# One written order of work for each engine, six banks without fixed roles, rings of buffers, and weights that stay resident

**Profile.** The page is one execution under the profiler, slowest core; times in us unless marked ns, Lnnn a source line. Parts: engine busy times, 40 slices in busy tenths (PEclk is TensorE's granted clock), DMA queues, the critical chain, the costliest instruction groups (busy, mean ns, idle before and its releaser), DMA issues.

```text
span 560.6 us, 11962 instructions
## 1 busy us (share of the span) xinstructions
PE 460.6 (82%) x4446; PEld 337.3 (60%) x4446; DVE 265.6 (47%) x706; ACT 244.4 (44%) x537; POOL 232.4 (41%) x382
## 2 busy tenths in 40 slices
PE   0557688787988989998878877988888988989996
PEld 0533456465756657676656645756556655669885
DVE  0523724554756556553564465655456555511112
ACT  0122232444465555554543534555455554575220
POOL 5242525763746353445555438454223324052000
PEclk9985877798999999998998898999899999999999
DMA  8733612423343433355223313335331222000001
GB/s 209 174 99 93 167 38 65 121 57 100 86 119 110 105 107 84 93 175 130 73 63 84 97 28 103 105 102 143 102 110 45 63 65 68 18 4 1 18 17 34
DMA packets 74787, 48.71 MB, mean 87 GB/s; under 512 B 38968, under 2 KB 71696, under 8 KB 74728
## 3 DMA queue, kind: packets, MB, share of 16 engines
q1 hardware_dynamic: 64580, 37.82, 26.2%
q10 hardware_dynamic: 10148, 10.11, 6.2%
HBM read 17.27 MB, written 0.93 MB: 32 GB/s over the span
## 4 chain that ended last, share of the span: by engine, by line
PE 59%; DVE 15%; DMA 8%; POOL 6%; issue 6%; SPq 3%; ACT 2%; ACTq 0%; POOLq 0%; DVEq 0%
PE bank L575 9%; DVE nmax L943 9%; PE bank L581 7%; PE bank L526 7%; DMA q_stack<-nm_t 6%; PE bank L481 6%; PE bank L500 5%; PE bank L645 5%; PE bank L598 5%; PE bank L635 4%; PE bank L547 3%; PE bank L535 2%; POOL x_norm L1151 2%; SPq L883 1%; DVE ctx_norm L1042 1%
## 5 line engine op out<-in xcount | busy, mean ns | idle before, releaser
L943 DVE TENSOR_REDUCE nmax<-bank 112x1 f32<-112x375 f32 x256 | 127.7, 541 | 139.3 <-PE bank L500 139.2
L713 ACT ACTIVATE prob<-bank 125x448 f32<-125x448 f32 (+1 forms) x224 | 119.7, 543 | 122.3 <-PE bank L481 113.4
L500 PE MATMUL bank<-k_stack,q_stack 96*128 96x375 bf16 x256 | 73.7, 339 | 17.8 <-DVE nmax L943 8.6
L481 PE MATMUL bank<-q_stack,k_stack 99*128 99x112 bf16 x768 | 70.7, 218 | 16.2 <-DMA q_stack<-nm_t 13.4
L481 PEld LDWEIGHTS bank<-q_stack,k_stack 99*128 99x128 bf16 x768 | 49.7, 100 | 39.6 <-DMA q_stack<-nm_t 17.1
L575 PE MATMUL bank<-ctx_t,wkv 128*128 128x375 f32 x128 | 59.4, 597 | 2.8 <-ACT ctx_t L734 1.8
L500 PEld LDWEIGHTS bank<-k_stack,q_stack 96*128 96x128 bf16 x256 | 25.3, 101 | 55.3 <-DVE nmax L943 34.9
L1145 POOL TENSOR_SCALAR x_veps<-x_mv 112x1 f32<-112x1 f32 x32 | 7.3, 229 | 108.6 <-DVE x_mv L937 108.1
L581 PE MATMUL bank<-wkv,ctx_t 128*125 128x256 f32 x192 | 51.3, 406 | 0.0
L526 PE MATMUL bank<-prob,v_tokens 125*17 125x112 f32 x1536 | 51.1, 267 | 0.1
L1156 POOL CAST k_parts<-k_rest 128x375 bf16<-128x375 f32 x32 | 15.9, 497 | 81.7 <-DVE k_rest L993 81.7
(11 more groups left out here) (114 smaller groups left out, 734.2 us busy)
## 6 DMA issues: line engine op xcount, KB each, us to landing
k_stack<-k_parts SPq DMA_DIRECT2D x192, 93.8 KB, 2.2
q_stack<-job_part SPq DMA_DIRECT2D x144, 56.0 KB, 2.0
ctx_tokens<-in_ctx_dram ACTq DMA_DIRECT2D x14, 375.0 KB
k_self_stack<-job_part SPq DMA_DIRECT2D x48, 56.0 KB, 2.5
late_space<-in_L_xcond_mlp_w_dram ACTq DMA_DIRECT2D x2, 1024.0 KB, 5.8
late_space<-in_L_xcond_ada_w_dram SPq DMA_DIRECT2D x1, 1536.0 KB, 6.2
gate_self<-gate_rows SPq DMA_DIRECT2D x8, 112.0 KB, 3.2
k_self_stack<-gate_rows SPq DMA_DIRECT2D x1, 896.0 KB, 6.1
```

The lines of the kernel that those rows point to most:

```text
L481: last = pe.matmul(sh.score_t[n % 2][:, j * T:(j + 1) * T], keys, sh.q_all[:, b, o:o + T], start=True, stop=True)
L500: last = pe.matmul(bank[:, 0:L], sh.q_all[0:DEEP, b, place(k) * T:place(k) * T + P], sh.k_st[i % 2][0:DEEP, k, 0:L], start=True, stop=True)
L713: act.activation(sh.prob[n % NPROB][0:rows, :], sh.score_t[n % 2][0:rows, 0:GH * T], ACT.Exp, scale=SCALE).then_inc(sg.exp_done, 1)
L943: dve.tensor_reduce(sh.nmax[i % 2][:, place(k):place(k) + 1], sh.score[n % 2][0:T, 0:L], AX_X, ALU.max, negate=True).then_inc(sg.max_done, 1)
```

**Timings so far.**

| | before |
|---|---|
| median of 3 executions | 560.78 us |
| lowest and highest | 558.12 and 564.99 us |
| the profiled execution's span | 560.6 us |
| TensorE matmuls busy | 460.6 us (82%) |
| VectorE busy | 265.6 us (47%) |
| ScalarE busy | 244.4 us (44%) |
| GpSimd busy | 232.4 us (41%) |
| chain that ended last, share of TensorE / VectorE / DMA | 59% / 15% / 8% |
| bytes moved by DMA | 48.71 MB |

**Reference program.**

```python
# first layer
xq, xkv = _ada_ln(x_q, t_vec, Wss_q, bss_q), _ada_ln(x_kv, t_vec, Wss_kv, bss_kv)
q, (k, v) = heads(xq @ Wq + bq), heads(xkv @ Wkv + bkv)
x = x_q + softmax(q @ k.T / sqrt(16)) @ v @ Wp + bp
# second block: adaptive parameters m from silu(mod) @ ada_w + ada_b
h = layer_norm(x) * (1 + scale_msa) + shift_msa
x = x + (mha(*split(h @ qkv_w + qkv_b)) @ self_o_w + self_o_b) * gate_msa
h = layer_norm(x, norm2_g, norm2_b)
x = x + mha(h @ q_w + q_b, *split(context @ kv_w + kv_b)) @ cross_o_w + cross_o_b
h = layer_norm(x) * (1 + scale_mlp) + shift_mlp
x = x + (gelu(h @ mlp_w1 + mlp_b1) @ mlp_w2 + mlp_b2) * gate_mlp
```

**Patch.** The grid of steps and its tables are gone. Each engine has a list of its own, written out in full (`PE_ORDER`, `DVE_ORDER`, `ACT_ORDER`, `POOL_ORDER`, `SP_ORDER`): a letter for the kind of work, the attention or batch, a part, and on TensorE after `@` the bank. F are first scores and their maxima, C the maxima's split, N their transposition, S a unit of transposed scores with its exponential, P a group of value products, 1, 2 and 3 the end of an attention, T, K, V, X, Q, Z, W the transpositions and projections, H, G, M, A, B the preparation, D and E the MLP. Two banks stay with the transposed scores; the six others are used by any work, each with a counter of its own. Buffers form rings: four key stacks in place of two, three value buffers in place of two, five query slots and five self-attention slots in place of eight each, three normalised-token and three context buffers in place of two. Weights of the first and the last layer have separate space. The value products go in groups of three units (two in a self attention) that wait once. The biases arrive as 11 loads of contiguous rows and are transposed by TensorE, ahead of them the conditioning vector arrives; the first exponential no longer stands behind all small loads on ScalarE. The keys of an attention are stacked by 6 DMAs in place of 12, the transposed maxima are loaded by SyncE in place of ScalarE, and so are nearly all other loads.

```diff
+N_KST, N_V, N_Q, N_SELF, N_PROB, N_XT, N_CTX, N_GATE, N_BANK = 4, 3, 5, 3, 6, 3, 3, 2, 6
...
+SEQ = [0, 1, 2, 3, 4, 5, 6, 7, 8, 9, 10, 11, 12, 13, 14, 15, 16, 17, 18, 19, 20, 21, 22, 23]
+LN_ORDER = [0, 1, 2, 3, 4, 5, 6, 7, 8, 9, 10, 11, 12, 13, 14, 15, 16, 17, 18, 19, 24, 20, 25, 21, 26, 22, 27, 23, 28, 29, 30, 31]
...
+PE_ORDER = """
+H0@0 M0@1 M1@2 T0@3 T0.1@4 G0@5 X0@0 X1@5 Q0@2 T1@1 T1.1@0 K0@3 K0.1@4 Q1@2 X2@1 V1@0 Q2@5 V1.1@2 V0@3 V0.1@1 T2@4
+T2.1@0 K1@5 V2@2 K1.1@3 T3@1 T3.1@4 V2.1@0 B0@5 X4@2 F0@1 F0.1@3 F0.2@4 F0.3@0 Q4@5 K2@2 F0.4@1 F0.5@3 F0.6@4 F0.7@5
+F0.8@0 F0.9@1 F0.10@3 F0.11@4 F0.12@5 F0.13@0 F0.14@1 F0.15@3 A0@4 K2.1@5 N0@0 T4@1 T4.1@3 X3@2 A1@4 K3@0 F1@1 F1.1@3
+F1.2@2 F1.3@5 S0 S0.1 F1.4@1 S0.2 F1.5@3 S0.3 F1.6@2 S0.4 F1.7@5 S0.5 F1.8@1 S0.6 F1.9@3 S0.7 F1.10@2 F1.11@5 F1.12@1
+F1.13@3 F1.14@2 F1.15@5 K3.1@1 Q3@3 P0@2 F2@5 F2.1@0 F2.2@3 P0.1 N1@1 S0.8 S0.9 F2.3@5 F2.4@0 F2.5@1 S0.10 P0.2 S0.11
+F2.6@3 F2.7@5 F2.8@0 P0.3 S1 S1.1 F2.9@1 F2.10@3 F2.11@5 10@2 S1.2 F2.12@0 F2.13@1 S1.3 F2.14@3 S1.4 F2.15@5 S1.5 K4@0
+S1.6 K4.1@1 S1.7 P1@3 X5@5 F3@2 N2@0 P1.1 F3.1@1 F3.2@0 Q5@5 F3.3@2 S1.8 S1.9 F3.4@1 F3.5@5 F3.6@0 S1.10 F3.7@2 P1.2
+F3.8@1 F3.9@5 S1.11 S2 F3.10@0 F3.11@2 S2.1 P1.3 S2.2 S2.3 F3.12@1 F3.13@5 F3.14@0 F3.15@3 V3@2 S2.4 S2.5 V3.1@1 P2@5
+S2.6 N3@0 S2.7 P2.1 S2.8 X6@3 S2.9 T5@2 T5.1@4 S2.10 P2.2 S2.11 F4@1 F4.1@0 F4.2@2 K5@4 K5.1@1 S3 S3.1 F4.3@3 F4.4@0
+F4.5@2 P2.3 S3.2 F4.6@3 S3.3 F4.7@0 F4.8@2 S3.4 S3.5 P3@3 S3.6 F4.9@0 P3.1 S3.7 S3.8 F4.10@2 F4.11@4 F4.12@0 F4.13@1
+S3.9 F4.14@2 P3.2 F4.15@4 S3.10 S3.11 Q6@0 X7@1 20@2 P3.3 11@4 N4@0 30@2 Q7@1 21@5 12@4 V4@0 F5@2 F5.1@1 F5.2@5 X8@4
...
+F18.11@5 F18.12@3 F18.13@0 F18.14@1 F18.15@4 V19@5 V19.1@3 K19@0 N17@1 K19.1@4 T21@5 N18@3 T21.1@1 214@0 115@3 X21@5
+B2@4 314@1 K20@0 K20.1@3 S17 S17.1 Q21@5 215@4 S17.2 116@2 S17.3 X22@1 315@0 F19@3 K21@4 Q22@5 P17@2 F19.1@1 F19.2@0
+F19.3@3 F19.4@4 K21.1@5 F19.5@1 F19.6@0 F19.7@3 S17.4 S17.5 F19.8@4 X23@1 S17.6 F19.9@0 P17.1 F19.10@3 S17.7 F19.11@4
+S17.8 Q23@1 F19.12@0 P17.2 F19.13@3 F19.14@4 F19.15@5 S17.9 S17.10 216@1 F20@0 F20.1@3 S17.11 F20.2@4 S18 F20.3@0
+P17.3 F20.4@3 F20.5@4 F20.6@1 F20.7@0 S18.1 F20.8@2 S18.2 F20.9@3 F20.10@4 S18.3 F20.11@1 S18.4 F20.12@0 S18.5
+F20.13@2 S18.6 F20.14@3 S18.7 F20.15@4 V20@1 V20.1@0 T22@2 T22.1@3 P18@4 N19@1 F21@5 K22@0 K22.1@2 N20@3 F21.1@1
+F21.2@5 F21.3@0 S18.8 F21.4@3 S18.9 P18.1 F21.5@1 F21.6@5 S18.10 F21.7@0 P18.2 F21.8@3 F21.9@1 S18.11 S19 F21.10@5
+F21.11@0 S19.1 P18.3 S19.2 S19.3 F21.12@3 F21.13@1 F21.14@5 S19.4 P19@0 S19.5 S19.6 F21.15@3 V21@1 P19.1 S19.7 N21@5
...
+223@2 D2@5 323@0 X30@1 D2.1@4 D2.2@2 D2.3@3 D2.4@5 D2.5@0 X31@1 D2.6@4 D2.7@2 D3@3 D3.1@5 D3.2@0 D3.3@1 D3.4@4 D3.5@2
+D3.6@3 D3.7@5 E4@0 E6@1 E5@4 E7@2
+"""
+
...
+DVE_ORDER = """
+H0 s0 L0 L1 n0 s1 M1 M0 n1 L2 L3 s3 s2 K0 K0.1 L4 n2 n3 s4 K1 n4 K1.1 B0 L6 F0 F0.1 F0.2 F0.3 F0.4 F0.5 F0.6 F0.7 F0.8
+F0.9 F0.10 F0.11 F0.12 F0.13 F0.14 F0.15 K2 L5 C0 A0 N0 s5 K2.1 s6 F1 F1.1 F1.2 F1.3 F1.4 F1.5 F1.6 F1.7 F1.8 F1.9
+F1.10 F1.11 F1.12 F1.13 F1.14 F1.15 K3 C1 K3.1 F2 F2.1 N1 F2.2 F2.3 F2.4 F2.5 F2.6 F2.7 F2.8 F2.9 F2.10 F2.11 F2.12
...
+SP_ORDER = """
+l0 c0 l2 l19 l1 l3 c1 o1 o3 o2 l4 l20 c2 c3 l5 l10 c4 l12 Q0 l21 l7 l22 Q1 K0 l13 Q2 l14 c5 c6 l6 Q4 K1 N0 l8 c7 l9 K2
+l11 o4 N1 Q3 K3 N2 K4 l15 Q5 G0 g8 N3 g9 c16 l16 K5 N4 Q6 l17 Q7 Q8 Z8 N5 c17 l18 K6 Z9 Q9 c18 K7 N6 Z10 N7 Q10 N8 N9
+Q11 N10 Z11 Q12 c19 Z12 Q13 N11 Z13 Q14 N12 Z14 N13 Q15 K16 N14 Z15 g10 g11 c21 g12 c20 Q16 N15 g13 g14 K17 c23 Q17
...
-    sh.score, sh.score_t, sh.pv, sh.cx, sh.tb = bank[0:2], bank[2:4], bank[4], bank[5:7], bank[7]
+    sh.bank, sh.score_t = bank[0:N_BANK], bank[N_BANK:8]
...
-    wq, wkv, wo = sb("wq", [P, CH, C]), sb("wkv", [P, CH, 2 * C]), sb("wo", [P, CH, C])
-    sh.wq = [wq, sb("wqkv1", [P, CH, 3 * C]), wq]
-    sh.wkv = [wkv, None, wkv]
-    sh.wo = [wo, sb("wo1", [P, CH, C]), wo]
-    z = sb("late_space", [P, CH * 2 * HID + CH * B * T])
+    w = sb("weights0", [P, CH * 4 * C])
+    sh.wq = [w[:, 0:CH * C].rearrange("p (k n) -> p k n", k=CH), sb("wqkv1", [P, CH, 3 * C]), sb("wq2", [P, CH, C])]
+    sh.wkv = [w[:, CH * C:CH * 3 * C].rearrange("p (k n) -> p k n", k=CH), None, sb("wkv2", [P, CH, 2 * C])]
+    sh.wo = [w[:, CH * 3 * C:].rearrange("p (k n) -> p k n", k=CH), sb("wo1", [P, CH, C]), sb("wo2", [P, CH, C])]
...
-    sh.q_all = sb("q_stack", [AUG, B, QB], BF16)
-    k_space = sb("k_self_stack", [P, B, QB], BF16)
+    sh.q = sb("q_stack", [AUG, N_Q, QB], BF16)
+    self_space = sb("k_self_stack", [P, N_SELF, QB], BF16)
+    k_space = sb("k_stack", [P, N_KST, H, KW], BF16)
-    sh.k_st = [sb(f"k_stack{i}", [AUG, H, KW], BF16) for i in range(2)]
-    sh.v_sb = [sb(f"v_tokens{i}", [P, NT, H, D + 1]) for i in range(2)]
+    sh.v_sb = [sb(f"v_tokens{i}", [P, NT, H, D + 1]) for i in range(N_V)]
...
+def wait_filled(eng, sg, *fills):
+    eng.wait_ge(sg.filled, max(FILL_NO[f] for f in fills) + 1)
+
+
+def wait_read(eng, sg, *fills):
+    last = {}
+    for f in fills:
+        last[BANK[f]] = max(USE[f] + 1, last.get(BANK[f], 0))
+    for bank, count in last.items():
+        eng.wait_ge(sg.free[bank], count)
+
...
+    def take(f):
+        if USE[f] == 0:
+            pe.wait_ge(sg.bank_zero, BANK[f] + 1)
+        else:
+            pe.wait_ge(sg.free[BANK[f]], USE[f])
+        return sh.bank[BANK[f]]
...
+    def first_scores(f):
+        _, i, k = f
+        if f in PE_FIRST:
+            pe.wait_ge(sg.pads_set, N_KST)
+        j = JOB_NO["Q", i, 0]
+        pe.wait_ge(sg.job_in[j % 2], 16 * NTERM * (j // 2 + 1))
+        slot = POS[i] % N_Q
+        if cross(i):
+            pe.wait_ge(sg.k_in[CI[i] % N_KST], 16 * NTERM * (CI[i] // N_KST + 1))
+            bank = take(f)
...
+    def values(i, g):
+        if g == 0:
+            take(("P", i, 0))
+            if cross(i):
+                wait_read(pe, sg, ("V", i, 0), ("V", i, 1))
+                pe.wait_ge(sg.v_ones_set, CI[i] % N_V + 1)
+            else:
+                wait_read(pe, sg, ("W", i, 0))
+                pe.wait_ge(sg.v_ones_set, N_V + 1)
+        pv, rows = sh.bank[BANK["P", i, 0]], KT if cross(i) else T
+        pe.wait_ge(sg.exp_done, UNIT0[i] + (g + 1) * GROUPED[i])
+        for u in range(g * GROUPED[i], (g + 1) * GROUPED[i]):
...
+        pool.memset(sh.stack_ones, BF_ONES).then_inc(sg.ones_set[0], 1)
...
+    def rows_ordered():
+        pool.wait_ge(sg.rows_early_in, 16 * 4)
+        pool.wait_ge(sg.rows_late_in, 16 * (len(ROWS) - 4))
+        to, source = by_dimension(sh.rows_p[:, :], sh.rows[:, :])
+        pool.tensor_copy(to, source).then_inc(sg.rows_done, 1)
+
+    def stage_ordered(n):
+        pool.wait_ge(sg.w_in[STAGED[n]], 16)
+        to = (sh.wkv[0][:, :, 0:C], sh.wq[0], sh.wq[1][:, :, 0:2 * C], sh.wkv[2][:, :, 0:C], sh.wq[2][:, :, :])[n]
+        for c in range(CH):
+            out, source = by_dimension(to[:, c, :], sh.stage[n][:, c, :])
+            last = pool.tensor_copy(out, source)
+        last.then_inc(sg.staged, 1)
...
-            sp.dma_start(sh.k_st[i % 2][t:DEEP:NTERM, m * HC:(m + 1) * HC, 0:L], sh.kp[i % 2][:, w, m, :]).then_inc(sg.k_in[i % 2][m], 16)
+            sp.dma_start(sh.k_st[ci % N_KST][t:DEEP:NTERM, :, 0:L], sh.kp[ci % 2][:, w, :, :]).then_inc(sg.k_in[ci % N_KST], 16)
...
+    act.dma_start(sh.cond[:, :], ins["cond_1024"]).then_inc(sg.cond_in, 16)
+    act.wait_ge(sg.warm_set, 1)
+    act.activation(sh.warm[:, :], sh.warm[:, :], ACT.Exp).then_inc(sg.warm_set, 1)
+    load_rows(act, sh, sg.rows_early_in, ins, ROWS[:4])
+    for kind, i, n, _ in ACT_LIST:
+        if kind == "S":
...
+def load_rows(eng, sh, sem, ins, rows):
+    for name, count in rows:
+        at = ROW_AT[name]
+        eng.dma_start(sh.rows[at:at + count, :], ins[name].rearrange("(k p) -> k p", p=P)).then_inc(sem, 16)
...
+    def load_maxima(i):
+        wait_read(sp, sg, ("N", i, 0))
+        sp.dma_start(sh.q[DEEP:AUG, POS[i] % N_Q, 0:H * T].rearrange("a (h n) -> a h n", n=T), sh.nm_t[POS[i] % 2][:, :]).then_inc(
+            sg.nm_in[POS[i] % 2], 16)
...
+    for kind, i, n, _ in SP_LIST:
+        if kind == "K":
+            load_keys(i)
```

More of the change, by code:

```diff
@@ L103 @@
[L103 to L113, removed]
@@ L135 @@
[L135 to L152, removed]
-    return found
@@ L156, in each @@
[L156 to L172, removed]
@@ L184 @@
[L184 to L213, removed]
@@ new lines, with tokens, ranks @@
+"""
+def tokens(text):
+    found = []
+    for word in text.split():
+        what, _, bank = word.partition("@")
+        i, _, n = what[1:].partition(".")
+        found.append((what[0], int(i), int(n or 0), int(bank) if bank else None))
+    return found
+PE_LIST, DVE_LIST, ACT_LIST, POOL_LIST, SP_LIST = (tokens(t) for t in (PE_ORDER, DVE_ORDER, ACT_ORDER, POOL_ORDER, SP_ORDER))
+def ranks(order):
+    count, found = {}, {}
+    for kind, i, n, _ in order:
+        found[kind, i, n] = count.get(kind, 0)
+        count[kind] = found[kind, i, n] + 1
+    return found
@@ new lines, with firsts @@
```

(299 more changed lines are left out.)

1386 lines of the change are left out of this document (533 added, 853 removed), and 3 rows, old and new, of the table CROSS.

**Effect.** The edit saved 13.8% of the run time.

The kernel after the change takes 485.93 us (median of 4 executions, 480.76 to 487.49) against 560.88 us before (median of 4, 558.12 to 564.99). The ratio is 0.8623 with a 95% interval of 0.8557 to 0.869, so it is faster, by 75 us. A ratio is taken from fast executions alone, so it can differ a little from that of the medians (0.866 here), which take in every execution.

The account below looks back on a forecast made before the run. TensorE was taken to bound the kernel, busy 460.6 of 561 us. Gains of 28 + 5 + 7 + 5 + 5 = 50 us plus 6 for smaller gaps gave 561 - 56 = 505 us, between 486 and 530 us.

Parts of the forecast that it names:

- the premise that TensorE's busy time is fixed but for the clock: TensorE's matmuls, busy 460.6 of 561 us, stay almost unaltered; only 100 us of idle time and low-clock stretches can be won.
- The maxima's round trip: TensorE's waits of 21.2 us for the split row maxima and 13.4 us for their DMA: 28 of 34.6 us go.
- The wait on VectorE's maxima: TensorE's 8.6 us wait on VectorE's maxima with two banks should lose 5 us with six.
- The start: TensorE idles 18.0 us at first; with the conditioning vector handled first it begins 7 us earlier.
- The 7.3 us on the normalised context: TensorE's later wait of 7.3 us on the normalised context should lose 5 us.
- 6 us of small gaps: Smaller gaps that a denser order closes, added as 6 us of gain on top of the 50 us.
- the four terms: TensorE waits expected to go: 28 us on split and DMA, 5 on VectorE's maxima, 7 at the start, 5 on normalised context.
- 5 us of clock: TensorE's granted clock was 0.73 from 28 to 60 us; denser work gives back perhaps 5 us over the run.
- New waits: Waits at list heads and SyncE's ordered DMAs, taken to cancel against fewer key DMAs and uncounted smaller waits, give or take 15.
- the rival of the forecast: Late DMAs heading SyncE's list stall each of 24 attentions 3 us, 72 us, ending near 583 us; slower by over 2%: 0.05.

**Why the prediction was wrong.**

The measured 485.9 us lies just below the range of 486 to 530 us around the forecast of 505 us. The direction and the waits that would go were right. What failed is the premise that TensorE's busy time is fixed but for the clock: it fell by 26.6 us where 5 were forecast.

- **The main cause.** In the new order TensorE has other work while VectorE takes an attention's last maxima and splits them and a DMA carries them back, and the first scores can run ahead of their maxima. Waits of 21.2 us on the split and 13.4 us on the DMA fell to 0 and 2.4 us. With the transposition of the split maxima put close behind the scores in 11 attentions the new kernel took 511.0 us in place of 485.9, and the waits on the split were back with 25.0 us. With only two first scores open (computed but not yet read by VectorE) it took 511.1 us. Both of these and a late start undone together gave 552.0 us, 85% of the gain taken back.
- **The maxima's round trip, forecast as 28 of 34.6 us.** 32.2 us went.
- **The wait on VectorE's maxima, forecast as 5 of 8.6 us.** It went wholly. But the value of banks isn't those 8.6 us: with two first scores open the new kernel lost 25.1 us. And when the grid of the old kernel, with its two banks for first scores, was made to run them three to a step, the time rose to 609.5 us and that wait from 8.6 to 36.0 us. Order and banks were priced in the forecast as two separate terms; what one is worth depends on the other.
- **The start, forecast as 7 us.** TensorE began 15.6 us earlier (2.4 in place of 18.0 us), but waited 4.9 and 2.3 us soon after. With its first instruction held back by 21 us the new kernel lost 5.7 us by the medians (the intervals overlap), and nothing in the profiled execution. So 7 us is not refuted as a size, but not shown either: later waits took most of a delay up, and the packed work behind it ran at the full clock (1.00 against 0.89 from 28 to 60 us). The 7.3 us on the normalised context went wholly, where 5 were forecast.
- **Idle time in all, forecast as 45 us of waits and 6 us of small gaps.** It fell by 48.3 us. The agreement is partly luck: the waits named in the four terms lost 63.7 us, and new ones took 15.4 us net back.
- **Busy time, forecast as 5 us of clock and nothing else: the step that failed.** The forecast took it as given, since the matmuls stay almost the same, and put the effect of interruptions on it at nothing. It fell from 460.6 to 434.0 us. Even with the 6 us for small gaps counted here, 11 us stand against 26.6.
  - *Clock, 12.3 us.* TensorE's busy time at the lower level of the clock (0.5 of full speed) fell from 59.7 to 35.1 us, and at half speed half of such time is lost. The forecast had looked at one window only.
  - *Interruptions, 14.4 us.* With all of it at full clock the busy time would be 430.8 us before and 416.4 after. Counted in the traces, the same matmuls form 153 unbroken stretches (matmuls with no gap between them) before and 68 after, so each stretch less is worth 0.17 us (an estimate, 14.4 us over 85). The other runs bear it out: with two first scores open there are 135 stretches and 430.1 us, with four 69 and 419.6, with the transposition close behind the scores 76 and 416.5, with all three parts undone 140 and 429.3.
- **New waits, forecast to cancel against gains not counted, give or take 15 us.** First scores now wait 21.1 us, 18.4 of them for key DMAs by the landing times. No stall of 3 us in each attention came, as the rival of the forecast had it.

First scores in the two kernels, page lines (line, operation, forms, count, busy us and mean ns, idle before). Before:

```profile
L500 PE MATMUL bank<-k_stack,q_stack 96*128 96x375 bf16 x256 | 73.7, 339 | 17.8 <-DVE nmax L943 8.6
```

After:

```profile
L558 PE MATMUL bank<-k_stack,q_stack 96*128 96x375 bf16 x256 | 66.6, 335 | 23.1 <-issue 11.1
```

One matmul takes the same, 339 and 335 ns, yet the 256 of them cover 66.6 us in place of 73.7. A matmul overlaps with its neighbour when nothing stands between them: in the new kernel's timeline the scores that start at 350.37 and 350.83 us take 0.32 us each and lie partly under the transposed scores around them. (The 7.1 us are not a share of the gain by themselves: this busy time counts overlap of first scores among themselves alone, and they follow each other more often now.) A gap in front of a matmul costs its idle time and the overlap with its neighbour, and the list of waits shows only the first. The Trainium skill bears on this in Perfetto Trace Analysis, section Identifying the Most-Contended Engine: matmul occupancy measures poorly how near a kernel is to its bound, because matmuls are pipelined. The rows here agree, with a busy time of 460.6 and 434.0 us for the same work.

**What to carry to other kernels.**

When one engine's result makes a round trip through two others and a DMA, count the work that the list puts between its two ends, and count the buffers that this work holds in the meantime. Moving the scores alone in the old grid lost (609 us), the new order with two scores open won (511 us), and with six shared banks it won more (486 us). The list of waits that promises a gain understates it where waits also break up back-to-back matmuls: here each interruption fewer gave back about 0.17 us of busy time on top of its idle time. Price the clock over the whole run too, window by window. An earlier start is worth only what later waits do not take up, so follow it to the end before it is counted.
